# Splitting the packed maxima of a decoder layer's causal scores: first row block as units of its own, with a new order of all units

## The edit

The units of the diagonal half are now, for each of the row blocks 0 to 3 of the half by itself, as many p as fit in a bank: row block 0 with both p (2 x 128 columns a bank), row block 1 with both p (2 x 256), row blocks 2 and 3 one unit for each p (384 and 512 columns). That makes six units where there were five, and one reduction for each unit. The string ORDER is replaced by another one, which also gives other banks to all kinds of units. The number of stir units (z, matmuls on no data of the layer) stays 56. The packed score steps (opens, closes) are as before.

```diff
 ORDER = (
-    "rr6r0r1ssr2r3r6r0sgsggr6swm23m45m01m23z6fffr5fm01z2z3fz4m45ffm01r6m23m01z4z5ga45m23r6a01am23a45w6a12fffaw3w0"
+    "rr6r0r1ssr2r3r6r0sgsggr6swm01m23m45m01m23z6z6z5fffm45m01r6z3ffm45m01m23r6ga45m01m23fr6ffm45ffa01z2w3w6aa45a0"
...
-    max_units = {}
-    for c in range(QC):
-        t0 = c * TH
-
-        def diagonal(t, pairs, at):
-            return [(t0 + t, c * BANK, (t + 1) * P, p, True, at + n * (t + 1) * P) for n, p in enumerate(pairs)]
-
-        max_units[c] = [[(t0 + t, 0, BANK, p, False, 0)] for t in range(TH if c > 0 else 0) for p in range(HG // 2)]
-        max_units[c] += [diagonal(1, [0, 1], 0)]
-        max_units[c] += [diagonal(2, [p], 0) + diagonal(0, [p], 3 * P) for p in range(HG // 2)]
-        max_units[c] += [diagonal(3, [p], 0) for p in range(HG // 2)]
...
+    max_units = {0: [], 1: []}
+    for qb in range(TB):
+        w = (qb + 1) * P
+        c, k0 = qb // TH, qb // TH * BANK
+        n = min(BANK // (w - k0), HG // 2)
+        if c > 0:
+            max_units[c] += [(qb, 0, BANK, [p], False) for p in range(HG // 2)]
+        max_units[c] += [(qb, k0, w - k0, list(range(p, p + n)), True) for p in range(0, HG // 2, n)]
...
             def max_unit(u):
...
-                masked = unit[0][4]
-                for n, (qb, k0, w, p, diag, to) in enumerate(unit):
+                n = len(pairs)
+                for j, p in enumerate(pairs):
                     h = g * HG // 2 + p
                     for s, rows in enumerate(four):
                         at = slice(rows.start, rows.start + SH)
-                        mm = pe.matmul(ps[:, u.banks[s], to:to + w], q_stack[at, u.b % 2, c, h, qb % TH * P:(qb % TH + 1) * P],
-                                       k_stack[at, u.b % 2, h, k0:k0 + w], start=n == 0, stop=not masked)
+                        mm = pe.matmul(ps[:, u.banks[s], j * w:(j + 1) * w], q_stack[at, u.b % 2, c, h, qb % TH * P:(qb % TH + 1) * P],
+                                       k_stack[at, u.b % 2, h, k0:k0 + w], start=j == 0 or not diag, stop=not diag)
...
+                if diag:
                     for part in range(2):
                         at, keys = slice(part * P, (part + 1) * P), slice(part * HALF, (part + 1) * HALF)
...
+                            mm = pe.matmul(ps[:, u.banks[s], 0:n * w].rearrange("p (j w) -> p j w", j=n)[:, :, to], pick_h[rows, at],
+                                           causal[rows, keys].unsqueeze(1).broadcast_to([HALF, n, HALF]), start=False, stop=part == 1)
                 mm.then_inc(max_scores, 1)
...
             def take_max(u):
...
-                for group in reductions(unit):
-                    qb, k0, w, p, diag, at = group[0]
-                    n = len(group)
-                    ins = dve.tensor_reduce(first[:, k0 // BANK, :, p:p + n, qb % TH],
-                                            pair(u)[:, :, at:at + n * w].rearrange("p j (h w) -> p j h w", w=w),
-                                            AX.X, ALU.max, negate=True)
-                ins.then_inc(max_taken, 1)
+                to = first[:, k0 // BANK]
+                dve.tensor_reduce(to[:, :, pairs[0]:pairs[-1] + 1, qb % TH],
+                                  pair(u)[:, :, 0:len(pairs) * w].rearrange("p j (h w) -> p j h w", w=w),
+                                  AX.X, ALU.max, negate=True).then_inc(max_taken, 1)
```

More of the change, by code:

```diff
@@ new lines @@
+    "1ffaom45aa23w6wm45m01m23caa45oa01am56m34a01ooom56sa01m23z4z4m01m45m23ggr6am01sz4m34aa56z2z1z0wwm56m12m34r0sa"
+    "o56m12oa56a34z0m01m56oa34m01ooom56a34xz0xm12o34a56oa01m23m56a01m23oa56m01w4a23m56a01aa23m56m01a23aam45om23m0"
+    "1oa34m56goaa23m45m01oom56m34wa01ooz6a56a01o34oa56m23a01om56a23a01om23a45m01om56m34z2wra12aa56z0z0z4a12aaa45z"
+    "6z0z6aa01m56m34om01a56aooa34m56oor1a23aaa01m56z4z4az4o01m23m45gr6m23m01rr4m56rga01a23aom45m01a23om56a34m01ao"
+    "om23m45awa01z6oer6arm23a01bo45ogm01m23ooom45om01a23r6o01m45a23om01p23z5z6a01a45rm23p6m45m23a01p6ppem45z2a23a"
@@ new lines @@
+    "01r6brm01m23om01a45op23m01m45z6m01m23p6m01a45m23p6pp0p2p3p4paa56a01aaop2p5p6p4a01aoa56a23p0op04a23r6ggp01p24"
+    "m01rr6p01p23p45m01z6z6p45a23p01z6z6m34p56rm01ooom23m56m01p4p3a01go45oppa23m45a01r6m01a23m45oa01m23a45aopa01m"
+    "23ra56opppom01m45aaa23r6p01aa45m23op6p0m45m23p1ooom45p6p0m23p1p4p5p6p1pa23ar4a01ggpppp5p2z3o01a34aaa56oapppp"
+    "m01p23p4p6r5m34a01oa56oaoa34ppppp01m56p2p3p4z6xm56ga23aapa01pr4m23m01z5ppp45p6m45p23m01p6p4oo23appa01a56ooa1"
+    "2m34p56oom01m23m45p6a23m01tp4poa01a23o56oa01oa34m01m56ooa01pm23p45m01m23m45p6m23m01a45p6pp5aa01m34p2p5p6pa01"
@@ new lines @@
+    "oaaa23am01z4z4p5p2p6p4a01oa23m56a01p4oooxea56p02rr5r4o56p01p24rr6p01p45p23oa56p01p34oa01m56p23m01m45p6a01m45"
+    "m23p6a45a01a23appom45om01m23a56a01argm45m23aa01apz6a45om23a45paa01opm45a23m01r6pm45m01m23rp45ooom01p6z5m23m4"
+    "5p0p1p6m23m01m45p6p2p3p0p6o12aaa45ap3pr0ra12pm56ppp4p0om12a56gooopoaa01m45pr3o12pprp56p4p0a23poaaa01z5m45ppm"
+    "23pp01p6p4ap5a01a23boopoom01m45pppp23gp6o01om23p45p6m01a23a45p6ppp0p1a45a23p6p45om23m45a01p6p3ppa12a45r0tm12"
+    "m56a34aom01m23a56roa01ap56m23om56m01p4m56m23p0pp1p4p6aa23p5opam01a23a45p6om23a01oop6p4a23a01p6o45a23p6om45p0"
@@ new lines @@
+    "2m45om45p01gp24r6rp01p23p45m01a23p56p01a34m56p01m34m56p0a23m45p1pa45aeoa23m01m45r6m01m23pa45aoaa01aa45opa01m"
+    "23appom45pm01ra23r6a45aam23p01gooom45m23m01p6r5gm23m01p6p4p5p2p6m34m01p5p2p4bp3a56ao01ooa23ppxppp0p1pa45aa23"
+    "r6pppp01m45p3p6ooom45a23agpppr1o23pp56p4p1p0paa23aa56oa01m23om45m23pppp01p6m45p01m23p6p1ppp45ooxa23m01m45gp6"
+    "a01m23tp4oa23o01a56oa01a45ppm23om01a56a23aroa01ea45om23p01m45m23m01p6m23m45m01p6pp3aap2a45p6p3paa01m45ocp6p1"
+    "p2a45op6a01a45m23ooop6m01r2p35r2ro01p56p02p45r6ra01p23p45m23a01oggp56a23p01oa56m23p01oa23a45am01p6m23m01p4pp"
@@ new lines @@
+    "a56a12r0m34m56aaa12oaa01m23pa45apoa01a45m23pporm01bom45m23aar6m45rp01m23oom45a01ap6m23p0p1m45m23p6p0m45p1p6m"
+    "23p0p1a56o23p0gpoa34aa01pppp2m56op4oooa23aaa01ppppm56r4o01ap23p5p6opa23a45pppp01p6p2p3pa45oooopm01ppp23p6m45"
+    "o01om23p45p6a23m01a45gp6ppp0p1a23a45p6p23om45a23a01p6m01m45a23p6aa01a23ppaaoom34ra01am56om12a34r0m23p45ooa01"
+    "a23m45p6m01m45a23p6m23a45m01oopp2p6p4p5o01prr3rp6p2p5p4a01oa23m01a56p4oa23p05a23ar4p01p25p01op01p45m12ogta34"
+    "p56p12roa34am56p01m23ggm56m01p4p6paa23apa01m45oa23r6aa23m01m45oooa23aaa01apr6o45m23ppoa45pm01om23ep56m01oom2"
@@ new lines @@
+    "3oa45ap6o01m23p4m01p5m23p6p4p5m01p6p4m23a56p1p2a34aaa01abpopppp2p6m01a45a23oooa01ppppm45om23r6a45m23p01p6p4a"
+    "23a01o56oa23a45ppppp01p6p2p3oa56a23aoppm01m45oppp23m01p6m23p01p6a45m23a01p6ppataa45ap23om56m01p2p4ppm01a23a5"
+    "6ar4a23a56om01aaa23aoom45om01p23o56a01m23m45p6m23em01p4pp2p3p6p5pa01om23p6baa45a01p3p2p6aom45aa12aop6oom34p0"
+    "5o34om23p01p25p01ooop01a23p56gm01oa34p56p01a34o56p01a45a23p1p4a56ppoa34m01a56oa34a56m01paa34oa56aaa01aoppm56"
+    "m23om01a45ooa23m01pp45m23a01m45p6m23op0m45p1p6cp2om45m01p3p6p2p5p4a01o56oa56ppppp4a23p0m56opa01a34pppp56p2p1"
@@ new lines @@
+    "m23a01oa56ppppp23p4p0p6aa45oa01appppm23p45p6ooap56a01p2p4ph6h5aa23a01h4h23ptoooa01a23h6h4a23ha01o56oa34oha01"
+    "a23a56ooaa01h23a56aaoh4a12h5hah2h1h4h3eoooohh1h6o34h6h2u34v01bh5u3h05uuv4vvu23h01h24u6uh01h23h45u6u0uv23h56u"
+    "1u4h23v0u4h23vu05v4v2h3vv2v6u04h3v0v15u34v05hu23u01v23hhu56hhv12v34hu6uuv01h56v2vh4uh2h5h3vuuvh0h1h6h2uh5h3u"
+    "01hhhhh4h5hu0u1u2u6hu4u3vvhhh01h2h5vv45uuuuhhhhh23h1h4h0u6u4v0v1v5v3hv6uv2hhhh56h4z6vuuuu45h01vvvv6v2u34vvvh"
+    "6h2hvv34u5u6v12uv3v0z0z3z1z1z1vz1z1z3z1z2z3hz3z3z1uvttt"
@@ L1057, in max_unit @@
                 c, g, i = u.idx
-                unit = max_units[c][i]
+                qb, k0, w, pairs, diag = max_units[c][i]
                 free(u)
@@ L1069, in max_unit @@
                         at = slice(rows.start, rows.start + SH)
-                        mm = pe.matmul(ps[:, u.banks[s], to:to + w], q_stack[at, u.b % 2, c, h, qb % TH * P:(qb % TH + 1) * P],
-                                       k_stack[at, u.b % 2, h, k0:k0 + w], start=n == 0, stop=not masked)
-                if masked:
-                    ends = [to + w for qb, k0, w, p, diag, to in unit]
-                    n, apart = len(unit), ends[-1] - ends[0]
+                        mm = pe.matmul(ps[:, u.banks[s], j * w:(j + 1) * w], q_stack[at, u.b % 2, c, h, qb % TH * P:(qb % TH + 1) * P],
+                                       k_stack[at, u.b % 2, h, k0:k0 + w], start=j == 0 or not diag, stop=not diag)
+                if diag:
                     for part in range(2):
                         at, keys = slice(part * P, (part + 1) * P), slice(part * HALF, (part + 1) * HALF)
-                        first = ends[0] - P + part * HALF
+                        to = slice(w - P + part * HALF, w - HALF + part * HALF)
                         for s, rows in enumerate(four):
[L1079 to L1085, removed]
+                            mm = pe.matmul(ps[:, u.banks[s], 0:n * w].rearrange("p (j w) -> p j w", j=n)[:, :, to], pick_h[rows, at],
```

(1 more changed line is left out.)

## What the kernel has to compute

```python
q, k, v = split_heads(x @ Wq + bq), split_heads(x @ Wk + bk), split_heads(x @ Wv + bv)
att = jnp.einsum('bhqd,bhkd->bhqk', q, k) * scale
att = jnp.where(mask, att, jnp.float32(-jnp.inf))      # mask = tril of 1024 x 1024
att = jax.nn.softmax(att, axis=-1)
y = jnp.einsum('bhqk,bhkd->bhqd', att, v) @ Wo + bo
...
x = _layernorm(x + self_attention(x))
x = _layernorm(x + cross_attention(x, ctx, mask))
x = _layernorm(x + down(silu(gate(x)) * up(x)))        # bitlinear: quantised activations and weights
```

## Where the time went without the edit

| what | value |
|---|---|
| median of three runs | 831.57 us (829.43 to 832.48) |
| the profiled execution's own time | 831.57 us |
| its span in the profile | 829.8 us |
| granted TensorE clock, mean | 0.992 |
| PE (TensorE matmul) busy | 775.7 us, 93% |
| DVE (VectorE) busy | 679.3 us, 82% |
| ACT (ScalarE) busy | 566.8 us, 68% |
| POOL (GpSimd) busy | 346.9 us, 42% |
| DVE maxima of scores (L1492) | 343.8 us in 352 instructions |
| PE matmuls of the maxima (L1070 is one of two score lines, L1085 the mask) | 107.8 us in 768, 41.8 us in 640 |

### Profiler output for the unedited kernel

One profiled execution on the slowest core, in us unless ns is written; L12 is line 12 of the kernel. 1 busy time (PEld: TensorE's weight loads), 2 busy tenths in 40 slices (PEclk: granted clock), 3 DMA queues, 4 the chain that ended last, 5 costly groups with the idle time before them and its releaser, 6 DMA issues.

```text
span 829.8 us, 19748 instructions
## 1 busy us (share of the span) xinstructions
PE 775.7 (93%) x7316; PEld 379.5 (46%) x7342; DVE 679.3 (82%) x1286; ACT 566.8 (68%) x657; POOL 346.9 (42%) x587
## 2 busy tenths in 40 slices
PE   9898999999999999999999999999999988999878
PEld 6534345344554435434563443544435343545536
DVE  6899998589996899859999599974999769735597
ACT  3467865659757688556876779765896589755485
POOL 5762355423442335514254073552346221552245
PEclk9999999999999999999999999999999999999899
DMA  6640012110220001120021011111110000000001
GB/s 188 184 129 21 1 24 62 37 36 20 61 52 27 2 20 47 52 51 29 17 75 33 1 41 51 35 27 22 40 25 27 1 22 13 27 27 1 1 2 52
DMA packets 37231, 32.81 MB, mean 40 GB/s; under 512 B 9828, under 2 KB 33348, under 8 KB 37140
## 3 DMA queue, kind: packets, MB, share of 16 engines
q1 hardware_dynamic: 33796, 28.89, 12.4%
q0 software_dynamic: 1440, 1.48, 0.7%
q10 hardware_dynamic: 1904, 1.18, 0.6%
HBM read 14.55 MB, written 4.19 MB: 23 GB/s over the span
## 4 chain that ended last, share of the span: by engine, by line
PE 54%; DVE 30%; ACT 7%; issue 5%; POOL 2%; DMA 1%; ACTq 0%; SPq 0%; DVEq 0%; POOLq 0%
DVE shift L1492 17%; PE ps L887 9%; PE ps L1117 9%; PE ps L900 5%; PE ps L1102 5%; PE ps L1070 5%; PE ps L967 3%; DVE amax L1442 2%; PE ps L997 2%; PE ps L851 2%; ACT probs L1232 2%; PE ps L992 2%; PE ps L1009 2%; DVE region L1388 2%; PE ps L1040 2%
## 5 line engine op out<-in xcount | busy, mean ns | idle before, releaser
L1492 DVE TENSOR_REDUCE shift<-ps 128x2 f32<-128x1024 f32 (+3 forms) x352 | 343.8, 1023 | 36.7 <-PE ps L1085 20.2
L1232 ACT ACTIVATE probs<-ps 128x1024 f32<-128x1024 f32 x288 | 285.2, 1023 | 117.1 <-PE ps L1102 113.4
L1117 PE MATMUL ps<-probs,v_aug 128*32 128x512 f32 (+3 forms) x1536 | 155.7, 495 | 0.3
L766 POOL TENSOR_SCALAR_AFFINE_SELECT probs<-probs 128x512 f32<-128x512 f32 x128 | 79.6, 636 | 154.0 <-ACT probs L1232 152.9
L1070 PE MATMUL ps<-k_stack,q_stack 48*128 48x512 f16 (+3 forms) x768 | 107.8, 327 | 12.9 <-DVE shift L1492 6.4
L1102 PE MATMUL ps<-q_stack,k_stack 49*128 49x512 f16 (+3 forms) x768 | 105.1, 327 | 10.6 <-DVE shift L1492 4.9
L1102 PEld LDWEIGHTS ps<-q_stack,k_stack 49*128 49x128 f16 x768 | 32.2, 94 | 99.9 <-issue 32.6
L1070 PEld LDWEIGHTS ps<-k_stack,q_stack 48*128 48x128 f16 x768 | 33.1, 94 | 97.3 <-DVE shift L1492 31.6
L1117 PEld LDWEIGHTS ps<-probs,v_aug 128*32 128x32 f32 x1536 | 34.1, 108 | 38.9 <-issue 32.5
L1313 DVE RECIPROCAL rden<-ps 128x16 f32<-128x16 f32 x64 | 16.1, 251 | 43.7 <-PE ps L876 43.4
L1366 DVE TENSOR_REDUCE shift<-ps 128x8 bf16<-128x512 f32 x64 | 40.0, 682 | 13.5 <-PE ps L978 13.3
(11 more groups left out here) (241 smaller groups left out, 1372.7 us busy)
## 6 DMA issues: line engine op xcount, KB each, us to landing
q_stack<-part_sb SPq DMA_DIRECT2D x164, 32.0 KB, 2.0
k_stack<-part_sb SPq DMA_DIRECT2D x147, 32.0 KB, 2.0
xT<-in_x_cols SPq DMA_DIRECT2D x8, 512.0 KB, 4.1
xt<-in_x SPq DMA_DIRECT2D x8, 512.0 KB, 4.0
out_x<-xt SPq DMA_DIRECT2D x7, 512.0 KB, 3.0
q_stack<-shiftT SPq DMA_DIRECT2D x128, 1.0 KB
k_stack<-part_sb POOLq DMA_DIRECT2D x45, 32.0 KB, 2.1
region<-in_w_gate SPq DMA_DIRECT2D x4, 256.0 KB, 4.2
```

Source lines behind the costliest of these rows:

```text
L766: pool.affine_select(out=blk, in_=blk, compare_op=ALU.is_ge, fill=0.0, base=0, pattern=[[0, HG], [1, P]], channel_multiplier=-1).then_inc( ...
L1117: mm = pe.matmul(ps[DV * i:DV * (i + 1), SUM_BANK, off:BANK], v_aug[:, kb, at:at + DV], probs_of(b, n)[:, i, :], start=first, stop=last)
L1232: act.activation(to, src, ACT.Exp, scale=exp_scale).then_inc(probs_ready, score_counts(b, n, p))
L1492: ins = dve.tensor_reduce(first[:, k0 // BANK, :, p:p + n, qb % TH], pair(u)[:, :, at:at + n * w].rearrange("p j (h w) -> p j h w", w=w), ...
```

## A guess before measuring

TensorE was taken to bound the kernel, busy for 775.7 of 829.8 us. Masks at +3.0 us and VectorE's -1.4 us net +1.6, handovers zero, the order returning about a microsecond: 832 us, range 824 to 841 us.

## Timing with the edit

Run time went up by 0.78%.

The changed kernel takes 836.42 us (median of 23 runs, 831.77 to 842.79) against 829.43 us for the kernel before (23 runs, 826.03 to 832.48). The ratio is 1.0078, with a 95% interval of 1.0059 to 1.0098: slower, by 6.5 us. The prediction started from 831.57 us, the median of the kernel's first three runs; it forecast a rise of under 1 us. The profiled execution took 836.3 us, its span is 834.1 us.

What follows compares the result with a forecast made beforehand.

Steps and rivals of the forecast that it cites:

- The forecast of 832 us: Whole kernel: likeliest time 832 us, staying within half a per cent; slower by over 0.5% was given 0.30.
- The likeliest class, no change: Whole kernel: time within 0.5% of before, chance 0.40, against 0.30 each for faster and slower.
- TensorE's extra mask matmuls: Diagonal halves: 128 more mask matmuls at 71 and 57 ns, 5.6 us more TensorE work, weighted to 3.0 us.
- TensorE's 54% share of the chain: The chain that ended last lies 54% on TensorE; this weight turned 5.6 us of mask work into 3.0 us.
- VectorE's saving: Diagonal halves: 32 reductions of 512 elements replace 64 of 256, 4.8 us less on VectorE, weighted by 0.30 to 1.4 us.
- The handovers: 32 more handovers of a bank pair could add waits, but new units hold pairs half as long; put at zero.
- the new order: New order of all units: not derivable, expected to return about a microsecond of the net 1.6 us.
- The strongest way to the other side: Six finer units feed VectorE more evenly, closing 11 us of TensorE's idle against 5.6 us mask work: 826 us, faster.

## Review

### Why the prediction missed the slowdown, and what of it held

The main cause first. TensorE's granted clock was at its low level more often in the changed kernel: a mean of 0.988 over 25 executions, against 0.994 over 56 of the kernel before. That is 4 to 5 of the 6.5 us lost; about 2 us are left at an equal clock (833.5 us against 831.8 us at 0.992). That the low clock itself costs time is shown in two traces of the kernel before, unchanged: the same stretches of instructions took 0.36 to 0.47 us longer for each microsecond at the low clock, and the same time where neither had it. What in the change makes the clock drop more often is not shown.

- **The forecast of 832 us, within half a per cent.** The kernel takes 836.4 us, inside the range of 824 to 841 but slower by 0.78%, an outcome that had been given 0.30. The likeliest class, no change, missed. The forecast started from 831.6 us, three runs of a kernel that takes 829.4 us over 23, so the time itself was missed by 4 us, and the change by 6: a rise of under 1 us was forecast and 6.5 us came.
- **TensorE's extra mask matmuls, 5.6 us more work, worth 3.0 us of time.** The counts were right, and the line of the masks went from 41.8 to 47.9 us of busy time. But that is not what they add to the engine. With exactly these masks in the old order, and nothing else changed, the kernel took 829.5 us, a ratio of 0.9999 (0.9977 to 1.0020), and over 250 us at the high clock TensorE was busy for 242.02 us with 54 matmuls more against 242.03 us without. The step that failed is the price of one matmul as its line's busy time divided by count (57 to 71 ns): these matmuls overlap others in the pipeline, and the change splits the masks into more instructions without adding a column. Weighting by TensorE's 54% share of the chain could not mend that.
- **VectorE's saving, 4.8 us, worth 1.4.** Each new reduction took 676 ns, as read from another one (682 ns), and the durations of all maxima sum to 355.5 us where they summed to 360.2, 4.7 us less. The line's busy time went only from 343.8 to 343.1 us, because neighbouring reductions overlap: by 16.4 us in all before and 12.4 after. The two reductions of one packed unit had overlapped by 0.085 us in 53 of 64 cases, 4.5 us together, and that is what splitting them gave up.
- **The handovers, put at zero, and the new order, put at minus one microsecond.** Together these two terms came out at about plus 6, with the masks and the saving both near nothing. The sum looked at idle time alone (54 us in all) and left the clock out, although the page before already had a clock of 0.992, some 13 us at the low level. The time follows the clock with about 640 us for one unit in every kernel whose clock varied much, an estimate of 0.38 us for each microsecond at 1.2 GHz (640 x 0.5 / 834), within what the two traces show. Adding and taking away matmuls on no data moves both: with 19 groups of four taken out, the kernel before fell from a clock of 0.994 to 0.9885 and was slower by a ratio of 1.0035 (1.0011 to 1.0060), though it had less to do; with 17 pairs added ahead of waits in four places, the changed kernel's clock rose to 0.991 and its ratio fell from 1.0078 to 1.0023.
- **The strongest way to the other side, a fifth of the idle time closed.** It did not come: idle was 53.5 us in the changed kernel's page against 54.1 in the page before, and 49.3 in an execution of the same kernel before with the clock at 0.996.

Open is first why the clock drops more often. In the places looked at, it fell behind several short waits close together; but the idle time as a whole is the same, the kernel before has such places too, and no run shows that the changed kernel has more of them. Which of them drops the clock differs from one execution to the next (0.978 to 0.996 for the changed kernel). Open is also how the 2 us at an equal clock, and the clock's part, divide between the units and the order. With the split units put into the old order the kernel took 866.8 us, and with packed units in the new order 848.4 us, against 829 and 836 for the two that fit, so neither half has a price of its own, and the handover of a sixth unit could not be measured apart from its place. Nor was it tried how much another search would find for either set of units.

### What to carry to other kernels

Read the mean clock of every run beside its time before any other explanation, and compare kernels at an equal clock: here that split a 0.8% loss into a clock part and a schedule part in one table. Where two executions of one kernel differ, cut both by the same instructions and see which stretches differ. The busy time of a line divided by its count is no price for one more of its matmuls; compare the engine's whole busy time in a stretch at one clock. Work of no use on the busiest engine can be better than free if it keeps the clock up. A hand-tuned order belongs to its units: judge a new partition only with an order made for it, and don't read either half's price from a mixed kernel.

### What the runs showed of the hardware

The clock fell behind stretches without any long wait: in the changed kernel 2.75 us of TensorE work in 4.40 us were followed by 0.53, and the longest single wait there was 0.85 us. The same was seen at 173 us of the kernel before without 19 of its groups of filler matmuls (1.99 us of work in 3.60 us, then 0.51). The Trainium skill, "TensorE: Matmul & The Clock Gate", Part 1, tells that a clock gate sets the array to 1.2 or 2.4 GHz by how busy the engine has been; the two levels in these traces, 0.5 and 1.0, agree.

A microsecond at the low clock cost 0.36 to 0.47 us of time in the same instructions of the same kernel, on a core whose TensorE is busy for 93 to 94% of the span.

And 128 mask matmuls of 128 columns issued as 256 of 64 columns left TensorE's busy time (242.02 us against 242.03 over 250 us) and the kernel's time (0.9999) where they were.
